# Down product of a transformer block: half of the scaling and adding moves from VectorE to ScalarE and GpSimd

### Which function is being tuned?

```python
def _ternary_linear(x, w):
    alpha = jnp.mean(jnp.abs(w))
    w_t = jnp.sign(w) * (jnp.abs(w) > 0.5 * alpha).astype(w.dtype)
    w_q = w + jax.lax.stop_gradient(w_t - w)
    rms = jnp.sqrt(jnp.sum(x * x, axis=-1, keepdims=True)) / jnp.sqrt(jnp.asarray(x.shape[-1], x.dtype))
    return jnp.einsum('bsd,fd->bsf', x / (rms + 1e-08), w_q)
...
x = x + attention(layernorm(x), W, b)
h = gelu(_ternary_linear(layernorm(x), w_up))      # 128 -> 512 features
x = x + _ternary_linear(h, w_down)                 # 512 -> 128 features
```

### What does the change do?

In steps 9 to 13 VectorE adds tiles 0 and 1 of the down product only. ScalarE scales tiles 2 and 3 out of PSUM into a new buffer `y`, two steps later, between two of its heads; GpSimd adds `y` to `x`. Tiles 0 and 1 now always stand in `psV`, and tiles 2 and 3 of the shared steps in `psO`, so a down product waits for the reading of the one just before it, not of the one two before.

```diff
+        FIRST_SHARED, LAST_SHARED = A_END + 1, B_END - 3
+        def shared(s):
+            return FIRST_SHARED <= s <= LAST_SHARED
...
-        def down_bank(s):
-            return psV if s % 2 == 0 else psO
+        def down_bank(s, t):
+            if s == B_END - 1:
+                return last_down[t // 2]
+            return psV if t < 2 or not shared(s) else psO
...
+            def scale_down(s):
+                act.wait_ge(down_done, s - A_END + 1)
+                act.wait_ge(rrms_ready, s - A_END + 1)
+                if shares(s) >= 3:
+                    act.wait_ge(x3_pool, shares(s) - 2)
+                for t in (2, 3):
+                    last = nc.scalar.activation(y[:, s % 2, (t - 2) * D:(t - 1) * D], down_bank(s, t)[:, t, :],
+                                                ACT.Copy, scale=rrms[:, s % 2, t:t + 1])
+                last.then_inc(y_ready, 1)
...
                 h_head(s, 0)
+                if shared(s - 2):
+                    scale_down(s - 2)
                 h_head(s, 1)
...
+            def add_half(s):
+                pool.wait_ge(y_ready, shares(s))
+                nc.gpsimd.tensor_tensor(x[:, s - A_END, 2 * D:4 * D], x[:, s - A_END, 2 * D:4 * D], y[:, s % 2, :],
+                                        ALU.add).then_inc(x3_pool, 1)
...
                 if s + 3 < B_END:
                     roots(s + 3)
+                if shared(s - 2):
+                    add_half(s - 2)
...
-                add_ffn(s - 1)
+                add_ffn(s - 1, (0, 1) if shared(s - 1) else range(TILES))
...
-                elif g == 1:
+                else:
                     pe.wait_ge(x2_ready, GROUPS)
-                else:
-                    pe.wait_ge(x3_ready, g - 1)
-                out = down_bank(s)
+                    pe.wait_ge(x3_ready, g if s < B_END - 1 else g - 1)
+                    if shares(s - 1):
+                        pe.wait_ge(y_ready, shares(s - 1))
```

More of the change, by code:

```diff
@@ L137, in build @@
         rmsd = sb("rmsd", [P, TILES])
-        rrms = sb("rrms", [P, TILES])
+        rrms = sb("rrms", [P, 2, TILES])
+        y = sb("y", [P, 2, 2 * D])
         last_meansq = sb("last_meansq", [P, TILES])
@@ L231, in build @@
         x3_ready = sem("x3_ready")
+        y_ready = sem("y_ready")
+        x3_pool = sem("x3_pool")
         last_q_done = sem("last_q_done")
@@ L264, in xn_pool_count, with shares @@
             return sum(1 for m in range(n + 1) if pool_tiles(m))
-        def down_bank(s):
-            return psV if s % 2 == 0 else psO
+        FIRST_SHARED, LAST_SHARED = A_END + 1, B_END - 3
+        def shared(s):
+            return FIRST_SHARED <= s <= LAST_SHARED
+        def shares(s):
+            return max(0, min(s, LAST_SHARED) - FIRST_SHARED + 1)
+        def down_bank(s, t):
+            if s == B_END - 1:
+                return last_down[t // 2]
+            return psV if t < 2 or not shared(s) else psO
         def key_bank(n):
@@ L295, in _ @@
                 sp.wait_ge(x3_ready, g + 1)
+                if shared(A_END + g):
+                    sp.wait_ge(x3_pool, shares(A_END + g))
                 sp.dma_start(out_v[g], x[:, g, :]).then_inc(stored, 16)
@@ L783, in rms_reciprocal @@
                 dve.wait_ge(rms_ready, g + 1)
-                nc.vector.reciprocal(rrms[:, :], rmsd[:, :]).then_inc(rrms_ready, 1)
+                if shared(s - 2):
+                    dve.wait_ge(y_ready, shares(s - 2))
+                nc.vector.reciprocal(rrms[:, s % 2, :], rmsd[:, :]).then_inc(rrms_ready, 1)
             def add_ffn(s, tiles=range(TILES)):
@@ L789, in add_ffn @@
                 dve.wait_ge(down_done, g + 1)
-                out = down_bank(s)
                 for t in tiles:
                     last = nc.vector.scalar_tensor_tensor(
-                        out=x[:, g, t * D:(t + 1) * D], in0=out[:, t, :], scalar=rrms[:, t:t + 1],
+                        out=x[:, g, t * D:(t + 1) * D], in0=down_bank(s, t)[:, t, :], scalar=rrms[:, s % 2, t:t + 1],
                         in1=x[:, g, t * D:(t + 1) * D], op0=ALU.mult, op1=ALU.add)
-                if TILES - 1 in tiles:
+                if TILES - 1 in tiles or shared(s):
                     last.then_inc(x3_ready, 1)
@@ L1132, in project_down @@
                         lo = h_lo[:, s % 2, c, t * P:(t + 1) * P]
-                        nc.tensor.matmul(out[:, t, :], hi, tern[:, 1, c * P:(c + 1) * P], start=(c == 0), stop=False)
-                        last = nc.tensor.matmul(out[:, t, :], lo, tern_half[:, c * P:(c + 1) * P],
+                        nc.tensor.matmul(down_bank(s, t)[:, t, :], hi, tern[:, 1, c * P:(c + 1) * P], start=(c == 0),
+                                         stop=False)
+                        last = nc.tensor.matmul(down_bank(s, t)[:, t, :], lo, tern_half[:, c * P:(c + 1) * P],
                                                 start=False, stop=(c == FC - 1))
                     if s == B_END - 1 and t == 1:
-                        out = last_down[1]
                         last.then_inc(down_done, 1)
```

### Where does the old version spend its time?

How to read it: one execution, slowest core, us unless ns; L and a number is a source line. 1 busy time by engine, 2 the same in 40 slices (tenths; PEclk the granted TensorE clock), 3 DMA queues, 4 the chain that set the end, 5 groups by cost and what they waited for, 6 DMA issues and landing times.

```text
span 126.6 us, 3444 instructions
## 1 busy us (share of the span) xinstructions
PE 116.2 (92%) x1211; PEld 87.5 (69%) x1211; DVE 113.3 (89%) x427; ACT 91.9 (73%) x213; POOL 86.2 (68%) x145
## 2 busy tenths in 40 slices
PE   4898699999999999999986997999999999999990
PEld 1244367949587595875936882988787969697980
DVE  2899989889799997999979798899999999988993
ACT  4584575969969699796995699929495949587500
POOL 2286598568889797898988659645979788512340
PEclk9999999999999999999999999999999999999998
DMA  3893000000000000000000000000120202020204
GB/s 108 292 372 119 3 0 5 0 0 3 5 0 3 0 5 0 3 0 0 5 0 0 0 0 0 5 0 27 66 83 5 83 0 83 5 85 5 83 0 166
DMA packets 3184, 5.12 MB, mean 40 GB/s; under 512 B 480, under 2 KB 1120, under 8 KB 3168
## 3 DMA queue, kind: packets, MB, share of 16 engines
q1 hardware_dynamic: 2880, 4.79, 10.5%
q10 hardware_dynamic: 288, 0.13, 0.5%
HBM read 2.82 MB, written 2.10 MB: 39 GB/s over the span
## 4 chain that ended last, share of the span: by engine, by line
PE 28%; DVE 26%; ACT 16%; issue 13%; POOL 13%; DMA 3%; ACTq 0%; DVEq 0%; POOLq 0%
POOL xn L491 5%; ACT prob L370 5%; DVE psQ L714 5%; PE psO L1088 4%; PE psT L1001 3%; POOL rms L512 3%; DVE h_lo L765 3%; PE psS L1058 3%; PE psS L1057 3%; PE psS L1056 3%; DVE x L792 3%; DMA b_col<-in_b_cols 3%; ACT psS L389 2%; DVE xT_lo L690 2%; ACT h_hi L396 2%
## 5 line engine op out<-in xcount | busy, mean ns | idle before, releaser
L491 POOL TENSOR_SCALAR xn<-x,nmean,rstd 128x128 f32<-128x128 f32 x56 | 24.9, 458 | 7.2 <-DVE rstd L758 5.3
L370 ACT ACTIVATE prob<-psS,nbias,scl 128x512 f32<-128x512 f32 x32 | 24.6, 779 | 3.9 <-DVE nbias L719 3.8
L497 POOL TENSOR_TENSOR p_lo<-prob,p_hi 128x512 f16<-128x512 f32 x18 | 20.6, 1157 | 5.9 <-ACT p_hi L376 5.9
L765 DVE SCALAR_TENSOR_TENSOR h_lo<-h_hi,psS 128x512 f16<-128x512 f16 x32 | 20.6, 678 | 1.0 <-ACT h_hi L396 0.8
L714 DVE TENSOR_REDUCE psQ<-psS 128x1 f32<-128x512 f32 x32 | 21.0, 687 | 0.0
L389 ACT ACTIVATE psS<-psS 128x512 f32<-128x512 f32 x32 | 17.7, 598 | 1.2 <-PE psS L1103 1.2
L396 ACT ACTIVATE h_hi<-psS 128x512 f16<-128x512 f32 x32 | 17.7, 624 | 0.0
L512 POOL TENSOR_TENSOR rms<-meansq,p_half 128x4 f32<-128x4 f32 x7 | 7.0, 1007 | 10.1 <-DVE on_diag L776 10.1
L479 POOL TENSOR_TENSOR root<-mv,p_half 128x8 f32<-128x8 f32 x8 | 13.1, 1637 | 0.7
L1072 PE MATMUL psO<-v_hi,p_hi 128*128 128x128 f16 x72 | 13.3, 219 | 0.0
L1073 PE MATMUL psO<-v_lo,p_hi 128*128 128x128 f16 x72 | 13.3, 219 | 0.0
(11 more groups left out here) (178 smaller groups left out, 351.1 us busy)
## 6 DMA issues: line engine op xcount, KB each, us to landing
x<-in_x SPq DMA_DIRECT2D x7, 256.0 KB, 5.3
out<-x SPq DMA_DIRECT2D x7, 256.0 KB, 2.1
ffn_w<-in_w_up_t SPq DMA_DIRECT2D x1, 256.0 KB, 4.1
ffn_w<-in_w_down_t SPq DMA_DIRECT2D x1, 256.0 KB, 4.8
out<-x SPq DMA_DIRECT2D x2, 128.0 KB, 1.7
w_nat<-in_w SPq DMA_DIRECT2D x1, 192.0 KB, 3.1
x<-in_x ACTq DMA_DIRECT2D x1, 128.0 KB, 3.0
x<-in_x SPq DMA_DIRECT2D x1, 128.0 KB, 2.8
```

Source lines behind the costliest of these rows:

```text
L370: nc.scalar.activation(prob[:, s % 2, j, :], psS[j][:, :], ACT.Exp, bias=nbias[:, j:j + 1], scale=scl[:, EXP_SCALE:EXP_SCALE + 1], accum_o ...
L491: last = nc.gpsimd.tensor_scalar(xn[:, n % 2, t * D:(t + 1) * D], x[:, n % GROUPS, t * D:(t + 1) * D], nmean[:, u, t:t + 1], rstd[:, u, t: ...
L497: nc.gpsimd.tensor_tensor(p_lo[:, s % 2, j, :], prob[:, s % 2, j, :], p_hi[:, s % 2, j, :], ALU.subtract).then_inc(plo_pool, 1)
L765: nc.vector.scalar_tensor_tensor(out=h_lo[:, s % 2, c, :], in0=h_hi[:, s % 2, c, :], scalar=-1.0 / S_H, in1=psS[c][:, :], op0=ALU.mult, op ...
```

### What were the times without the change?

| what | value |
|---|---|
| time before, median of 3 runs | 129.29 us (128.13 to 129.8) |
| the profiled execution's own time | 128.41 us |
| its span in the trace | 126.6 us |
| busy: PE, DVE, ACT, POOL | 116.2, 113.3, 91.9, 86.2 us |
| granted clock of TensorE over the span | 0.996 |
| POOL `p_lo` (128x512), mean of one | 1157 ns |
| POOL idle before its `xn` of 94.53, 100.67, 106.53 us | 0.59, 0.87, 0.59 us |

### What did the forecast say?

TensorE, needing about 5.8 us of a 6.13 us step, was taken as the limit. Minus 0.4, plus 0.4, plus about 0.1 us came to nothing; with the profiled execution below the median, 129.1 us, range 128.0 to 130.3.

### What happened to the run time?

New time over old: 1.0046, so close to no change.

The changed kernel takes 129.30 us (median of 20 runs, 128.41 to 130.21), the kernel before 128.69 us over its own 20 (the first three of them gave the 129.29 us): a ratio of 1.0046, 95% interval 1.0027 to 1.0065. Measured a second time it takes 129.13 us beside 128.74 us, and the ratio is 1.0015 (0.9984 to 1.0046). By these ratios it is slower by 0.2 to 0.6 us, far inside 2%. The ratios are the ones that come with an interval; the plain quotient of two medians differs from them by up to 0.0018. Left out everywhere are three executions of the kernel before, at the second measurement, that ran over 1.5% above its fastest. In four of the change's first 20 runs the mean granted clock of TensorE was 0.982 to 0.984, and they took 129.81 to 130.21 us; the profiled execution (129.92 us, span 128.1 us) is one of them.

The account below looks back on a forecast made before the run.

Parts of the forecast that it names:

- The tail: Step 15: 0.6 us of ScalarE evictions, where VectorE already waits 0.34 us, delays the last group's rests by about 0.4 us.
- The gain: VectorE loses two of four additions, about 0.55 us in each of five steps; TensorE leaves 0.4 us won over all.
- What I charged to TensorE: Down product at 100.34 waits for evictions ending near 100.15: 0 to 0.1 us a step, about 0.1 us summed.
- nothing: Whole kernel: no change that counts, from minus 0.4, plus 0.4, plus about 0.1 us; within 2%, chance 0.91.
- The rival way: Evictions late in every step: TensorE waits some 0.5 us in each of five, tail 2.9 us, 132.2 us; chance 0.05.

### Why was the prediction partly wrong?

**The main cause.** The change costs time because in step 15, the last one, ScalarE evicts two tiles of the group of step 13 between the first and second head of the last group. The second head comes 0.50 us later for it, VectorE's second rest waits 0.30 us, and what follows to the end moves with it: from step 15's gelus to the last additions it is 9.45 us with the change and 9.12 us before. With those evictions moved behind the heads, and the down product's wait for them dropped, which had held nothing up, it is 9.11 us, and the kernel takes 128.39 us, a ratio to before of 0.9986 (0.9957 to 1.0014). With the group of step 13 alone shared it is 9.44 us.

**The tail was right.** I had said that these evictions delay the last group's rests by about 0.4 us. It measures 0.33 us.

**The gain was mis-sized, and this step failed.** I had counted 0.4 us won: up to 0.3 us in the step that took 6.13 us and less in its neighbours, with TensorE's 5.8 us as the limit, and GpSimd's addition mostly inside idle time of 0.59 to 0.87 us. The change wins 0.11 us. The limit was a loop of GpSimd, 5.86 us a turn: it normalises, takes roots, and then waits 0.59 us while VectorE turns its roots into the factors of its next normalisation. The neighbours stood at 5.86 us already and had nothing to give; only the step of 6.13 us, which VectorE had stretched, could shrink. The addition takes 0.73 us, stands in the gap of 0.59 us and outlasts it, so two turns became 5.94 and 5.96 us. By ScalarE's copies, the step of 6.13 us shrank to 5.94 us, and the next grew from 5.86 to 5.95 us. With the first three additions moved to step 13, behind GpSimd's last normalisation, the turns are 5.86 us again and the steps up to 14 win 0.29 us: so the loop left 0.29 us to win, not 0.4 us, and the addition took 0.18 us of it. VectorE's lead went into waiting for roots, 1.4 us with the change and 1.3 us with the additions moved.

**What I charged to TensorE was nothing.** I had added 0.1 us for a down product that now waits for the evictions and for the additions just before it. The evictions end 0.23 us ahead of it (101.42 against 101.65 us), and with no group shared but the single bank kept the kernel runs at 0.9989 (0.9958 to 1.0020).

**Why "nothing" was not nothing.** My sum was -0.4 + 0.4 + 0.1 us. As measured it is -0.11 + 0.33 + 0 = +0.22 us; 0.22 of 128.7 us is a ratio of 1.0017. The 129.1 us that I named lay 0.2 us below the time before only because the profiled execution did; nothing in the change gave it that sign. That the measured 129.30 us is so near is luck: I started from 129.29 us, the median of three runs, and twenty runs give 128.69 us. The rival way that I named, evictions late in every step at 132.2 us, did not come.

**What stays open.** The first ratio, 1.0046 (1.0027 to 1.0065), is at least 0.35 us, more than the 0.22 us that steps 10 to 15 show; the second, 1.0015 (0.9984 to 1.0046), agrees with them. Both traces of the change reach step 10 late, by 1.32 us and 0.75 us. In both, VectorE waits 0.69 us for a load of `x` near 6 us, long before the first instruction that the change altered; in the first a granted clock of 0.50 between 8 and 10 us comes on top. Two of the experiments' kernels, with the same instructions as the change up to step 10, do not have this wait and reached step 10 at 84.89 and 84.75 us, ahead of the kernel before (84.94 us). That speaks for chance at the start of an execution, but two traces do not settle it. The four runs with a mean clock of 0.982 to 0.984 do not carry the first ratio alone: the other 16 have a median of 129.08 us.

**The price of the moved work.** VectorE saves 0.52 us a step (1.13 us for four additions, 0.61 us for two); for this ScalarE spends 0.50 us and GpSimd 0.73 us. The Trainium skill, page "GPSIMD Engine Reference", section "Engine selection", puts two-input elementwise work on GpSimd at about twice VectorE's time. No run here shows it, for VectorE never does the same addition. The Trainium skill, page "ScalarE: Activation LUTs", section "What ACT_TABLE_LOAD costs", gives an activation 186 ns plus 0.833 ns per element, and 93 ns more for each operand that holds one value per partition, as the scale does here; for 128 elements that makes an estimate of 386 ns. The trace agrees with 395 ns for one eviction.

### What carries over to other kernels?

Before a gain is counted, look in each step for what limits it next: here GpSimd's loop held the neighbouring steps at 5.86 us, and only the step of 6.13 us could shrink. Idle time on a helper engine is a free slot only if nothing in a loop passes through it: follow the value that the engine waits for, and if the engine itself began it, work put there lengthens every turn as soon as it outlasts the wait. Work that is moved off a busy engine belongs where no other engine waits for the next instruction in the queue; at the end of a pipeline, where the last group has no neighbour to hide behind, it goes behind the instructions that others need. Here the same evictions cost 0.33 us ahead of a head and nothing behind it.

### What did the runs show of the hardware?

The start of an execution varies more than the effect that was measured: step 10 was reached between 84.75 and 86.26 us in seven traces, while steps 10 to 15 repeat to 0.02 us in two traces of the same kernel. The two latest starts are the two traces in which VectorE waits 0.69 us for a load of `x` near 6 us. In the latest of them the granted clock fell from 1.00 to 0.50, the lower of its two levels (1.2 of 2.4 GHz), after a stretch in which TensorE was busy 0.97 of 2 us.
